# Two norms of VectorE's program per batch in other places: the second in front of the first residual sum, the third behind the router's index

**Profile.** One profiled execution on the slowest core, in us unless ns is written; L12 is line 12 of the kernel. 1 busy time (PEld: TensorE's weight loads), 2 busy tenths in 40 slices (PEclk: granted clock), 3 DMA queues, 4 the chain that ended last, 5 costly groups with the idle time before them and its releaser, 6 DMA issues.

```text
span 843.4 us, 22660 instructions
## 1 busy us (share of the span) xinstructions
PE 768.3 (91%) x6036; PEld 662.9 (79%) x6036; DVE 616.7 (73%) x2464; ACT 568.6 (67%) x2236; POOL 426.8 (51%) x881
## 2 busy tenths in 40 slices
PE   6899999999999999999999999998887798979982
PEld 5888888888878888888888888886565588979981
DVE  2945778777877777777777777778787676666567
ACT  4587776777777677777777767776566356646650
POOL 3012245655555455555665555555455466735542
PEclk9899999999999999999999999999899899999996
DMA  5501000000000000000000000022601012322265
GB/s 194 145 22 38 10 8 16 16 15 19 16 21 16 19 16 16 15 16 15 16 18 16 15 11 16 12 59 64 161 12 30 19 47 58 87 76 74 72 207 156
DMA packets 44324, 39.20 MB, mean 46 GB/s; under 512 B 10737, under 2 KB 38123, under 8 KB 44123
## 3 DMA queue, kind: packets, MB, share of 16 engines
q1 hardware_dynamic: 34792, 24.12, 10.6%
q0 software_dynamic: 4320, 8.89, 3.2%
q10 hardware_dynamic: 5088, 4.76, 1.8%
HBM read 25.69 MB, written 12.06 MB: 45 GB/s over the span
## 4 chain that ended last, share of the span: by engine, by line
PE 74%; DVE 15%; issue 5%; POOL 2%; ACT 2%; DMA 1%; DVEq 1%; ACTq 1%; SPq 0%; POOLq 0%
PE bank L740 12%; PE bank L741 9%; PE bank L742 9%; PE bank L839 8%; PE bank L808 6%; PE bank L942 6%; PE bank L756 6%; PE bank L770 6%; PE bank L816 5%; DVE xq L1445 2%; DVE z L1444 1%; DVE raw_x L1218 1%; PE bank L829 1%; DVE x_res L1598 1%; DVE qs L1441 1%
## 5 line engine op out<-in xcount | busy, mean ns | idle before, releaser
L563 POOL TENSOR_SCALAR var_x<-mv_x 128x1 f32<-128x1 f32 x96 | 35.4, 369 | 254.6 <-DVE mv_x L1223 253.7
L1050 ACT ACTIVATE probs<-bank,neg_top 128x78 f32<-128x78 f32 x512 | 157.8, 323 | 7.1 <-DVE neg_top L1379 6.9
L1036 ACT ACTIVATE probsT<-bank 78x512 f32<-78x512 f32 x128 | 75.9, 593 | 83.7 <-PE bank L816 83.3
L1050 ACT ACTIVATION_READ_ACCUMULATOR probs<-bank,neg_top 128x1 f32 x512 | 105.1, 205 | 0.0
L570 POOL DMA_INDIRECT ye_d<-G,row_out x71 | 71.1, 1001 | 56.4 <-DVE G L1338 45.8
L808 PE MATMUL bank<-G,hT 128*128 128x312 f32 x256 | 92.0, 441 | 0.5 <-ACT G L1085 0.5
L740 PE MATMUL bank<-ctxT_hi,A_lo 128*128 128x308 f32 x256 | 86.9, 339 | 1.3 <-DVE ctxT_lo L1448 1.3
L839 PE MATMUL bank<-probsT,V 78*64 78x128 f32 x1024 | 84.7, 286 | 2.9 <-ACT V L1069 2.3
L1379 DVE TENSOR_REDUCE neg_top<-bank 128x4 f32<-128x312 f32 x128 | 59.6, 465 | 36.7 <-PE bank L808 36.5
L770 PE MATMUL bank<-G 128*128 128x128 f32 x568 | 75.8, 276 | 7.5 <-DVE G L1338 5.4
L816 PEld LDWEIGHTS bank<-ident,probs 128*78 128x78 f32 x512 | 57.7, 118 | 30.7 <-DVE probs L1390 4.4
(11 more groups left out here) (266 smaller groups left out, 2175.0 us busy)
## 6 DMA issues: line engine op xcount, KB each, us to landing
xt<-xe_d SPq DMA_DIRECT2D x71, 64.5 KB, 2.1
patch<-ctx SPq DMA_DIRECT2D x34, 77.0 KB
rows<-ctx SPq DMA_DIRECT2D x30, 77.0 KB
G<-L_ffn_W SPq DMA_DIRECT2D x1, 2048.0 KB, 8.3
out<-x_res SPq DMA_DIRECT2D x8, 256.0 KB, 2.3
wv_lo<-ye_d ACTq DMA_DIRECT2D x3, 512.0 KB, 5.3
ye_d<-G,row_out POOLq DMA_INDIRECT x71
G<-L_xattn_Wkv SPq DMA_DIRECT2D x1, 1024.0 KB, 6.8
```

The source lines that it names most:

```text
L1036: act.activation(probsT[:, t % 2, :, :].rearrange("p h s -> p (h s)"), PT[0:JN, :], ACT.Copy)\
L1050: ins = act.activation(probs[:, s % 3, i, :], SC[s % 2][:, JN * i:JN * i + JN], ACT.Exp, bias=neg_top[:, s % 2, i:i + 1], accum_out=den[:, ...
```

**Starting point.**

| what | value |
|---|---|
| time, median of 3 | 849.59 us |
| profiled execution | 846.16 us |
| its span | 843.4 us |
| granted clock of TensorE, mean | 0.976 |
| PE busy | 768.3 us (91%) |
| DVE busy | 616.7 us (73%) |
| ACT busy | 568.6 us (67%) |
| POOL busy | 426.8 us (51%) |
| chain that ended last | PE 74%, DVE 15%, issue 5%, POOL 2%, ACT 2% |
| DVE h L1226 waiting for POOL rstd_x L613 | 32.0 us in 27 waits |
| DVE x_res L1424 waiting for PE bank L865 | 17.4 us in 28 waits |

**Computes.**

```
x = x + tanh(g_xattn[0]) * attention(layernorm(x), ctx)      # 16 heads over 77 context rows and one null row; layer norm of the output
x = x + tanh(g_ffn[0])   * bit_ffn(layernorm(x))             # quantise, 128 -> 512, conv of 3 taps, silu, quantise, 512 -> 128
x = x + tanh(g_xattn[1]) * (depool(rmsnorm(patches)) + rmsnorm(layernorm(x)) @ W_in.T + b_in)
x = x + tanh(g_ffn[1])   * moe(layernorm(x))                 # 8 experts, top 2, 128 -> 512 -> 128

def act_quant(x):
    scale = 127.0 / clip(max(abs(x), axis=-1), 1e-05)
    return clip(round(x * scale), -128, 127) / scale

def layernorm(x, eps=1e-05):
    m, v = mean(x, -1), var(x, -1)
    return (x - m) / sqrt(v + eps)
```

**Change tried.** In slot q = 1 the first and the second norm go in front of the residual sum of b - 3; its statistics and moments follow the sum directly. In slot q = 2 the third norm goes behind the router's index, two copies and the statistics of the patch. No instruction is added or removed, and no other engine's program changes.

```diff
                 if q == 1:
                     tile_of(s, 1)
+                    if valid(b + 1):
+                        need(dve, m["rs1"], b + 2)
+                        need(dve, m["hT_done"], b + 1)
+                        norm_by(h1[:, :], x_res[:, b + 1, :], mv1, r1).then_inc(m["h1_ready"], 1)
+                    if valid(b - 2):
+                        need(dve, m["rs2"], b - 1)
+                        need(dve, m["xT_done"], b - 2)
+                        norm_by(h2[:, :], x_res[:, b - 2, :], mv2, r2).then_inc(m["c_h2"], 1)
                     if valid(b - 3):
                         need(dve, m["w2_done"], b - 2)
                         need(dve, m["c_conv"], 5 * (b - 2))
                         dve.scalar_tensor_tensor(x_res[:, b - 3, :], T1[:, 0:D], back3[:, (k + 1) % 2:(k + 1) % 2 + 1],
                                                  x_res[:, b - 3, :], ALU.mult, ALU.add).then_inc(m["x3_ready"], 1)
-                    if valid(b + 1):
-                        need(dve, m["rs1"], b + 2)
-                        need(dve, m["hT_done"], b + 1)
-                        norm_by(h1[:, :], x_res[:, b + 1, :], mv1, r1).then_inc(m["h1_ready"], 1)
                     if valid(b - 3):
                         stats(b - 3, x_res[:, b - 3, :], raw3, raw_sem[3], m["x3_ready"])
-                    if valid(b - 2):
-                        need(dve, m["rs2"], b - 1)
-                        need(dve, m["xT_done"], b - 2)
-                        norm_by(h2[:, :], x_res[:, b - 2, :], mv2, r2).then_inc(m["c_h2"], 1)
                     if valid(b - 3):
                         moments(b - 3, raw3, mv3, raw_sem[3], m["st3"])
...
                         dve.max(best[:, :], T2[:, 0:E]).then_inc(m["c_gate"], 1)
-                    if valid(b - 3):
-                        need(dve, m["rs3"], b - 2)
-                        need(dve, m["T3_done"], b - 3)
-                        norm_by(h3[:, :], x_res[:, b - 3, :], mv3, r3).then_inc(m["h3_ready"], 1)
                     if valid(b - 4):
                         apart(dve, m["c_gate"], 3 * (b - 4) + 1)
                         dve.max_index(best_at[:, :], best[:, :], T2[:, 0:E]).then_inc(m["gate_taken"], 1)
...
                         dve.tensor_copy(at_all[:, b - 4, :], best_at[:, 0:2]).then_inc(m["c_gate"], 1)
+                    if valid(b - 3):
+                        need(dve, m["rs3"], b - 2)
+                        need(dve, m["T3_done"], b - 3)
+                        norm_by(h3[:, :], x_res[:, b - 3, :], mv3, r3).then_inc(m["h3_ready"], 1)
                     if valid(b - 2):
                         need(dve, m["rsc"], b - 1)
```

**Effect.** Change in run time: +1.7%.

The changed kernel takes 862.97 us (median of 4 runs, 862.36 to 863.62) against 849.56 us before (median of 4 runs, the fourth added to the three above): ratio 1.0166, 95% interval 1.0148 to 1.0183. It is slower by 13.4 us, outside the predicted range of 847.0 to 854.8. The profiled execution took 863.02 us. That is 16.9 us above the profiled execution before, which lay 3.4 us under its median.

The account below looks back on a forecast made before the run. TensorE was taken as bound, waiting regularly only for the quantised second norm. About 8 batches of 32 at 0.24 us, 1.9 us, perhaps some hundredths in the others, gave 851.3 us, range 847.0 to 854.8.

Parts of the forecast that it names:

- what bounds, and where: Steady stretch: TensorE bound, its one regular wait for the quantised second norm, 13.8 us in 25 waits.
- the third norm's move: Slot q = 2: lets the router's copies use VectorE's 32.0 us root wait; TensorE does not wait, counted as nothing.
- most of the delay would be hidden: Batches with GpSimd's copies: xq ends with the scatter's end, stretched to 0.59 us, which hides most of the 0.24 us.
- changes little: Batches with copies: a later start of xq matters little, as it ends at 328.88 with the scatter's end, 328.85.
- some hundredths: Batches other than the about 8 of 32 at 0.24 us: perhaps some hundredths of a us lost.
- the delay itself: VectorE: second norm starts about 441.76, sum at 442.02, quantisation at 442.93, 0.24 us later than before.
- The chain behind it: VectorE: 0.79 us from the sum's start to its moments' start, then 0.12 to the quantisation.
- 849.6 and 1.9: Forecast sum: 1.9 us is the loss from about 8 batches of 32 at 0.24 us.
- The strongest way to the other side: Root earlier relative to TensorE, sum not delayed: about 845 us; chance of faster by over 0.2% was 0.22.
- the forecast's 0.18 us per batch: With an earlier root, the chain is 1.09 - 0.91 = 0.18 us shorter, over 30 batches.

**Why the prediction was wrong.**

**The main cause.** Putting the second norm in front of the residual sum makes VectorE wait for GpSimd's root, which ends after TensorE's product. In the changed kernel this wait is 16.3 us in 28 times, where it was 1.5 us in 2, and the sum starts 0.57 us after the product instead of 0.04. The sum, its statistics, its moments and the quantisation move back, and in the batches with GpSimd's copies GpSimd's second scatter, which had held back the last instruction of this chain or none, now holds back the one before it. TensorE, which bounds the kernel, waits longer for the quantised norm: 29.1 us in all against 19.4, and a steady batch takes 19.58 us instead of 19.25. With the first and the second norm moved and the third left where it was, the kernel took 861.76 us. With the whole change, and the root made early by putting one scatter of GpSimd behind it, it took 842.91 us, while the same early root in the old order gave 852.96. So the new order is not slow by itself; it is slow because it waits for a root that isn't there yet. With the late root kept and only the second scatter moved out of the way, the kernel took 854.69 us: 8.3 of the 13.4 us go with the scatter's hold, and some 5 are left to the late root.

**Right: what bounds, and where.** The forecast said that TensorE is bound, that its one regular wait is for the quantised second norm, and that the norm placed first delays the sum because its root ends after the product. The trace shows the norm's wait 24 times from 115 to 600 us, 13.1 us in all.

**Right: the third norm's move is worth nothing.** Alone it gave 848.19 us (ratio 0.9994, 0.9968 to 1.0019). Of the 32.0 us of wait for the third root 21.5 went, and 14.1 came back as wait for TensorE's scores.

**Wrong, and the larger part of what the steady stretch lost: that in the batches with GpSimd's copies most of the delay would be hidden.** The quantisation ends with two instructions, first z, then xq, which TensorE transposes. The forecast reckoned that xq ends with GpSimd's second scatter anyway, so a later start "changes little". It took the end of the scatter as a wall for xq alone. Before, z began 0.22 us after the scatter's start and ran its 0.29 us; xq began at 0.54 and was held to 0.59 us. With everything shifted, z began at 0.57 and was itself held, 0.57 us long, and xq still needed its 0.29 behind that. The forecast also took the one batch that it had read for all with copies. Every third of them had nothing stretched to hide in: before, z began 0.51 us after the scatter's start, and xq took 0.30 us; after, z began at 0.63 and was held to 0.50 us. TensorE's wait grew by some 0.3 us in all of these batches (0.62 to 0.95 in most, 0.46 to 0.74 in every third), not by some hundredths. Over 20 steady batches, fifteen of them with the copies, it grew by 6.4 us, and 4.6 of these lie in the fifteen. With that scatter moved out of the way, and the late root kept, the kernel took 854.69 us, 8.3 us less.

**Wrong in size: the delay itself.** The forecast moved the quantisation 0.24 us later against the root, and in the trace it is 0.38 (1.38 us behind the root's end, 1.00 before). The norm did start 0.04 us behind the root, but right beside GpSimd's instruction for xb, and took 0.48 us in place of 0.34. So the sum followed its start by 0.41 us, not by 0.26. The chain behind it was forecast at 0.91 us and took 0.93. In the batches without the copies TensorE's idle time grew by 0.32 us (0.34 before, 0.66 after) where the forecast had 0.24.

**Left out: the clock in the last slots.** The 20 steady batches account for 6.6 of the 13.4 us (384.9 us before, 391.5 after). In the six batches behind them, where the experts' tiles begin, the kernel before took 123.2 us and the changed one 129.9, so 6.7 us more. Of these 1.9 are idle time of TensorE. The other 4.8 are busy time of the same 736 matmuls, 106.45 us in place of 101.68, at a mean granted clock of 0.87 in place of 0.92 (1.00 is the level of 2.4 GHz; a mean below it mixes in stretches at 1.2 GHz). The forecast had no term for this. In its four executions the changed kernel's mean clock was 0.965 to 0.969, and in 22 of 24 of the kernel before 0.972 to 0.976; with the early root it was 0.974 or 0.975 in eight of nine. Why it was lower was not isolated. Behind the steady stretch, in which it stood at 1.00, the clock first fell to the 1.2 GHz level near 568 us in the profiled execution of the changed kernel, about 1 us after TensorE had waited 1.21 us for xq; with the first two norms moved and the third left, a wait of 1.23 us at the same place was followed by no fall until 587 us, so the longer wait is not shown to be the reason. The stretch behind the last transpose differs by 3.4 us between the two profiled executions (160.4 and 163.8 us), but these are no part of the 13.4: the profiled execution before lay 3.4 us under its median, and with the third norm's move alone, in an execution of 848.68 us, this stretch took 163.0.

Two small slips of the forecast's own sums change nothing: 849.6 and 1.9 give 851.5, where it said 851.3, and 30 times 0.18 us below 849.6 is 844.2, where it said about 845.

**The strongest way to the other side** was named as a root that comes earlier, with about 845 us. Under that condition, made by moving one scatter, the time was 842.91; in the change as made the condition did not hold. The run is no test of the forecast's 0.18 us per batch alone, as the moved scatter also took away the second scatter's hold in the batches with the copies.

The Trainium skill, "SBUF — State Buffer", section "SBUF: two separate sides", says that VectorE in a 2-port mode and GpSimd share a port pair as an exclusive lock: whoever starts first has it for the whole instruction. Of this case's trace the ends of the held instructions agree: z ended at 390.73, the scatter at 390.69; xq at 405.81, the scatter at 405.78. That the lock lasts for the whole instruction does not agree for the scatter: z at 404.90 ran its plain 0.29 us inside a scatter that had begun at 404.68. By the page's rule, z taken to run in such a mode, it would have been held before the change too, and the two orders would differ less; the measurement decides.

**Not settled.** The kernel before with its second scatter late was not tried, so how much of the 849.6 us is such a hold on xq is open. So is the cause of the lower clock in the last slots, and with it whether those 4.8 us belong to the late root or to something else of the changed order; and so is most of the 3.4 us that the early root cost in the old order.

**What to carry to other kernels.**

Before putting an instruction in front of another to fill an idle gap, compare the time at which its last input stands with the end of the gap: here the input, GpSimd's root, came 0.12 us after the gap's end, and as VectorE starts its instructions in order, everything behind waited for these 0.12 us and then for the instruction itself, 0.57 us in all. Where an instruction is stretched to the end of another engine's instruction, don't take that end as a wall that absorbs delay: a shift can put an earlier link of the chain against it, and the links behind then come on top. Making the input earlier on the other engine (by putting one scatter behind the root) turned the same order from 13.4 us slower into 6.2 us faster.

**What the runs showed of the hardware.**

GpSimd's scatter, where it takes 1.10 us, holds z and xq of VectorE (SBUF to SBUF, 128x128, 0.29 us alone) only in its later part. In the kernel before, all 18 that began 0.21 to 0.51 us after a scatter's start took their 0.28 or 0.29 us, and all that began 0.53 to 0.83 us after it ended 0.02 or 0.03 us past its end, the earliest of them 0.6 us long; in the changed kernel 17 z began at 0.56 to 0.63 us and were held in the same way. Where the scatter comes later and takes 0.98 or 0.99 us, in the old order with the early root, the edge is not so sharp: six z that began 0.27 or 0.28 us after its start took 0.38 or 0.39 us. A batch before the change that lies on the early side:
```profile
346.92 1.10 POOL L628 DMA_INDIRECT xe_d<-xs,row_now  x1 [0.17 <-DVE mv_x L1223]
...
347.43 0.29 DVE L1444 TENSOR_SCALAR z<-h,qs 128x128 f32<-128x128 f32 x1
...
347.75 0.30 DVE L1445 TENSOR_SCALAR xq<-z,qs 128x128 f32<-128x128 f32 x1
```
Here z began 0.51 us in and got through, and xq at 0.83 took 0.30 us and ended at 348.05, 0.03 us behind the scatter's end: a start at 0.51 us or at 0.54 us decides over 0.3 us.
